# A graph network's first attention layer: leaky function before the mask, and one of four turned tiles copied by VectorE

**Profiler page.** The page is one execution under the profiler, slowest core; times in us unless marked ns, Lnnn a source line. Parts: engine busy times, 40 slices in busy tenths (PEclk is TensorE's granted clock), DMA queues, the critical chain, the costliest instruction groups (busy, mean ns, idle before and its releaser), DMA issues. The chain is left out here.

```text
span 1141.5 us, 23007 instructions
## 1 busy us (share of the span) xinstructions
PE 1057.2 (93%) x7149; PEld 758.6 (66%) x7181; DVE 694.6 (61%) x1739; ACT 453.4 (40%) x1139; POOL 428.1 (38%) x347
## 2 busy tenths in 40 slices
PE   4999978889999999999769999999999989999998
PEld 3444457677887887887546676676666845954883
DVE  8849879836125134133367888888878748714753
ACT  3010049733023023122135666666666416711650
POOL 5777777024271280460045455455455100000000
PEclk9999989999999999999868999999999989999999
DMA  8010000032032122120046666666555120000000
GB/s 281 14 43 9 10 10 8 0 111 74 2 109 73 37 73 73 37 73 0 5 129 168 165 177 179 165 166 161 147 152 150 36 74 1 1 1 0 2 1 37
DMA packets 66717, 84.29 MB, mean 74 GB/s; under 512 B 37938, under 2 KB 41074, under 8 KB 66419
## 3 DMA queue, kind: packets, MB, share of 16 engines
q0 software_dynamic: 15616, 39.34, 12.8%
q1 hardware_dynamic: 51058, 44.43, 12.8%
HBM read 78.29 MB, written 5.44 MB: 73 GB/s over the span
## 5 line engine op out<-in xcount | busy, mean ns | idle before, releaser
L1177 PEld LDWEIGHTS bank<-msg,ohy 128*64 128x64 f32 x1440 | 156.8, 138 | 46.5 <-issue 46.5
L1068 POOL DMA_INDIRECT shared<-xup_dram,rb x144 | 136.8, 950 | 124.3 <-DVE msg L1369 78.2
L1177 PE MATMUL bank<-msg,ohy 128*64 128x128 f32 x1440 | 178.5, 278 | 2.2 <-issue 2.1
L1180 PE MATMUL bank<-msg,ohy 128*64 128x128 f32 x1440 | 178.6, 278 | 0.0
L1180 PEld LDWEIGHTS bank<-msg,ohy 128*64 128x64 f32 x1440 | 156.8, 138 | 0.0
L1271 ACT ACTIVATE ohy<-oh,rb 128x64 f32<-128x64 f32 x576 | 146.5, 335 | 20.1 <-PE bank L1180 18.3
L294 POOL DMA_INDIRECT records<-rec,pos_i x128 | 136.0, 1063 | 41.1 <-issue 41.1
L1369 DVE TENSOR_TENSOR msg<-bank,shared 128x768 f32<-128x768 f32 x144 | 136.4, 947 | 0.0
L336 PE MATMUL bank<-ohs,ohd 128*128 128x512 bf16 x480 | 109.3, 379 | 4.9 <-DVE ohs L529 3.2
L336 PEld LDWEIGHTS bank<-ohs,ohd 128*128 128x128 bf16 x512 | 49.9, 98 | 64.6 <-DVE ohs L529 4.2
L172 POOL TENSOR_SCALAR wA_hi<-stage 128x2048 fp32r<-128x2048 f32 x7 | 13.4, 1920 | 165.7 <-PE bank L736 165.7
(11 more groups left out here) (277 smaller groups left out, 2256.4 us busy)
## 6 DMA issues: line engine op xcount, KB each, us to landing
w_sb<-in_L_gnn_W_dram SPq DMA_DIRECT2D x12, 512.0 KB
stage<-in_L_gnn_Wq_dram SPq DMA_DIRECT2D x4, 1024.0 KB, 5.2
stage<-in_L_gnn_Wk_dram SPq DMA_DIRECT2D x4, 1024.0 KB, 7.3
stage<-in_L_gnn_Wv_dram SPq DMA_DIRECT2D x4, 1024.0 KB, 5.1
stage<-in_L_gnn_Wskip_dram SPq DMA_DIRECT2D x4, 1024.0 KB, 5.0
stage<-in_L_gnn_Wlin_dram SPq DMA_DIRECT2D x4, 1024.0 KB, 5.3
shared<-xup_dram,rb POOLq DMA_INDIRECT x144, 3.6
records<-rec,pos_i POOLq DMA_INDIRECT x128
```

Of the source, the lines that this page charges most:

```text
L1068: pool.indirect_dma_start(sg[:, i, :], None, xup_dram.ap()[:, :], bass.IndirectOffsetOnAxis(ap=rb[:, b, i, R_SRC:R_SRC + 1].bitcast(I32), ...
L1177: pe.matmul(bank[0:GW, col * MUL:(col + 1) * MUL], rows[:, y, :], m[:, blk, :], start=(k == 0 and n in (0, 4)), stop=(k == FT - 1 and n >= ...
L1180: mm = pe.matmul(bank[GW:P, col * MUL:(col + 1) * MUL], rows[:, y, :], m[:, blk, :], start=(k == 0 and n == 0), stop=(k == FT - 1 and n == ...
```

**Old kernel.**

| | before |
|---|---|
| time, median of 3 runs | 1145.66 us (1139.87 to 1146.82) |
| profiled execution, time | 1143.28 us |
| profiled execution, span | 1141.5 us |
| PE busy (TensorE matmul) | 1057.2 us (93%) |
| DVE busy (VectorE) | 694.6 us (61%) |
| ACT busy (ScalarE) | 453.4 us (40%) |
| POOL busy (GpSimd) | 428.1 us (38%) |
| mask and maximum of the first layer (L595), 32 times | first at 155.5 us, last at 218.3 us |

**Reference program.**

```python
mask = zeros((n, n), bool).at[src, dst].set(True)             # n = 512
xh  = einsum('hoi,ni->hno', W, x)                             # 8 heads of 64
s_j = einsum('hno,ho->hn', xh, a[:, :64])
s_i = einsum('hno,ho->hn', xh, a[:, 64:])
e   = where(mask[None], s_i[:, :, None] + s_j[:, None, :], 0.0)
att = softmax(where(e >= 0, e, 0.2 * e), axis=2)
out = einsum('hij,hjo->hio', att, xh)
```

**Change tried.** VectorE applies the leaky function to the whole sum first (`leaky`, into `esc`), then the mask with the running maximum (`score`, into `lsc`); the maximum then only has to be negated (`negated`), and the leaky function on the maximum is gone. The copy of the turned tile 0 of each head goes from ScalarE to VectorE (`evacuate`), with a semaphore of its own; it stands at the end of the step c = 1. TensorE waits for whichever engine copies the tile (`evacuated`).

```diff
+                    def evacuated(h, c):
+                        if c == 0:
+                            pe.wait_ge(s_xTd, h + 1)
+                        else:
+                            pe.wait_ge(s_xTc, h * 3 + c)
...
                     def turn(h, c):
                         pe.wait_ge(s_ex, h * 4 + c + 3)
-                        pe.wait_ge(s_xTc, h * 4 + c + 1)
+                        if c >= 2:
+                            evacuated(h, c - 2)
+                        elif not isinstance(h, int) or h:
+                            evacuated(h - 1, c + 2)
...
                     def neighbours(h, c):
-                        pe.wait_ge(s_xTc, h * 4 + c + 3)
+                        evacuated(h, c)
                         pe.wait_ge(s_y, h * 4 + c + 1)
...
                     def exp_step(h, c):
                         act.wait_ge(s_nm, h * 4 + c + 1)
+                        if c == 2:
+                            act.wait_ge(s_xT, h * 4 + 1)
...
                         for c in range(NB):
                             exp_step(h, c)
-                            if c:
+                            if c > 1:
                                 evac_step(h, c - 1)
-                            elif not first:
+                            elif c == 0 and not first:
                                 evac_step(h - 1, NB - 1)
...
+                    def leaky(h, c):
+                        dve.wait_ge(s_ts, h * 4 + c + 5)
+                        dve.scalar_tensor_tensor(esc[:, c % 2, :], tsum[:, c % 2, :], 0.2, tsum[:, c % 2, :],
+                                                 ALU.mult, ALU.max).then_inc(s_em, 1)
+
                     def score(h, c):
-                        dve.wait_ge(s_ts, h * 4 + c + 5)
-                        dve.sem_inc(s_gate_dve, 1)
-                        dve.tensor_tensor_reduce(esc[:, c % 2, :], tsum[:, c % 2, :], maskT[:, c, :], 1.0, -3.0e38,
-                                                 ALU.mult, ALU.max, emx[:, c % 2:c % 2 + 1]).then_inc(s_em, 1)
-
-                    def leaky(h, c):
                         dve.wait_ge(s_em, h * 4 + c + 3)
                         dve.wait_ge(s_ex, h * 4 + c + 1)
-                        dve.scalar_tensor_tensor(nmx[:, c:c + 1], emx[:, c % 2:c % 2 + 1], 0.2,
-                                                 emx[:, c % 2:c % 2 + 1], ALU.mult, ALU.max).then_inc(s_lm, 1)
-                        dve.scalar_tensor_tensor(lsc[:, c % 2, :], esc[:, c % 2, :], 0.2, esc[:, c % 2, :],
-                                                 ALU.mult, ALU.max)
+                        dve.sem_inc(s_gate_dve, 1)
+                        dve.tensor_tensor_reduce(lsc[:, c % 2, :], esc[:, c % 2, :], maskT[:, c, :], 1.0, -3.0e38,
+                                                 ALU.mult, ALU.max, emx[:, c % 2:c % 2 + 1]).then_inc(s_lm, 1)
+
+                    def negated(h, c):
                         dve.wait_ge(s_lm, h * 4 + c + 1)
-                        dve.tensor_scalar(nmx[:, c:c + 1], nmx[:, c:c + 1], -1.0, None, ALU.mult).then_inc(s_nm, 1)
+                        dve.tensor_scalar(nmx[:, c:c + 1], emx[:, c % 2:c % 2 + 1], -1.0, None, ALU.mult).then_inc(s_nm, 1)
+
+                    def evacuate(h):
+                        dve.wait_ge(s_xT, h * 4 + 1)
+                        dve.wait_ge(s_o, h * 4 + 1)
+                        dve.tensor_copy(exT[:, 0, :, :].rearrange("p g n -> p (g n)"), ps[2][:, :]).then_inc(s_xTd, 1)
...
                             if not (last and c == NB - 1):
-                                score(*ahead)
+                                leaky(*ahead)
                             if not (first and c < 2):
                                 result(*behind, 0)
                             if not (last and c == NB - 1):
-                                leaky(*ahead)
+                                score(*ahead)
+                            if not (last and c == NB - 1):
+                                negated(*ahead)
                             if not (first and c < 2):
                                 result(*behind, 1)
+                            if c == 1:
+                                evacuate(h)
                             if c == 0 and not last:
                                 diagonal(h + 1)
```

More of the change, by code:

```diff
@@ L228, in graph_kernel @@
             s_t0, s_t0c, s_xh, s_xhc, s_zero = (sem(n) for n in ("s_t0", "s_t0c", "s_xh", "s_xhc", "s_zero"))
-            s_mT, s_mTc = sem("s_mT"), sem("s_mTc")
+            s_mT, s_mTc, s_xTd = sem("s_mT"), sem("s_mTc"), sem("s_xTd")
             s_v0, s_diag, s_sjb, s_ts, s_em, s_ex = (sem(n) for n in ("s_v0", "s_diag", "s_sjb", "s_ts", "s_em", "s_ex"))
@@ L410, in _ @@
                     mm.then_inc(s_bTp, 1)
-                    pe.wait_ge(s_xTc, 4 * H0 + 2)
+                    evacuated(H0 - 1, NB - 1)
+                    evacuated(H0 - 1, 0)
                     for c in range(NB):
@@ L417, in _ @@
                     act.sem_inc(s_ts, 4)
-                    act.sem_inc(s_xTc, 2)
                     act.sem_inc(s_ex, 2)
@@ L629, in head @@
                             if not (last and c == NB - 1):
-                                leaky(*ahead)
+                                score(*ahead)
+                            if not (last and c == NB - 1):
+                                negated(*ahead)
                             if not (first and c < 2):
                                 result(*behind, 1)
+                            if c == 1:
+                                evacuate(h)
                             if c == 0 and not last:
                                 diagonal(h + 1)
+                    leaky(0, 0)
                     score(0, 0)
-                    leaky(0, 0)
+                    negated(0, 0)
                     head(0, first=True)
```

**Predicted.** The prediction took VectorE to set the pace in the first layer's attention heads. It summed 1.8 us for seven heads (12.6 us) and 0.6 us for the last to about 13 us, giving 1159 us, range 1150 to 1166 us.

**Effect.** Slower: a run takes 3.1% more time than it did.

The changed kernel takes 1180.93 us (median of 4 runs, 1180.22 to 1181.43) against 1145.44 us for the kernel before: a ratio of 1.0307, 95% interval 1.0278 to 1.0336. It is slower by 35.5 us, outside the predicted range.

The account below looks back on a forecast made before the run.

Parts of the forecast that it names:

- one copy at a late place, 1.8 us per head, 13 us in all: First-layer heads: VectorE's late copy delays matmuls, broadcast, sum and next tile; 1.8 us for seven heads, 0.6 us for the last.
- The way to the other side: First-layer heads: broadcast not held up, so 5.1 us and 2.7 us saved outweigh eight copies (5.5 us); about 1143 us.
- leaky function, masked maximum and negation in direct succession cost zero to 0.1 us per tile: VectorE, each tile: negation waits for the maximum's read with no large operation in between; zero to 0.1 us lost, an estimate.
- the small operation saves at most 0.08 us per tile: VectorE, each tile: removing the 0.16 us operation wins at most 0.08 us, as the large one behind starts only 0.08 us later.
- way to 1143 us: First-layer heads, broadcast not held up: 0.16 us saved 32 times and seven 0.39 us waits outweigh eight copies.
- not the limit: ScalarE in the heads: one copy of 0.58 us per head leaves it, but it does not set the pace.

**Why the prediction was wrong.**

The prediction was 1159 us, 13 us slower than before, and the kernel took 1180.93 us, 35.5 us slower. The direction and one mechanism were right; two of its steps failed.

**The main cause.** The loss sits in the eight attention heads of the first layer, 74.2 us long before and 108.3 us after. VectorE's copy of the turned tile stands too late in its order, and TensorE stands still for it, 2.55 us in a head, before the matmuls that precede the next head's broadcast. TensorE's granted clock is lower as well, 0.74 up to 190 us and 0.77 in the heads after that, where it was 0.85 and 1.00 before (1.00 is 2.4 GHz, the lower level is 1.2 GHz, and a figure between them is a mean), and the broadcast takes 2.02 us in place of 1.08. With nothing moved but this copy, from the end of its step to the start, the changed kernel took 1163.57 us: 17.4 of the 35.5 us. The second cause is the new order on VectorE: alone, with all four copies left on ScalarE, it took 1158.08 us, 1.30% (1.04 to 1.57%) above the kernel before.

**The step "one copy at a late place, 1.8 us per head, 13 us in all": right in its chain and, at full clock, in its size.** The prediction held that the copy would end 1.8 us later than ScalarE's and that matmuls, broadcast, sum and VectorE's next tile would all follow. The trace shows just that chain: after the copy the neighbour matmuls, then the broadcast, then a wait of 2.24 us for the sum, in place of 0.39 us. With the copy moved and the old order of VectorE's operations, these matmuls started 3.26 us after the diagonal in place of 1.36, 1.9 us later. When TensorE was given unneeded matmuls in its wait, a head of the changed kernel at a clock of 1.00 took 11.2 us; a head of the reordering alone at that clock took 9.44 us, 1.8 us less. Over all heads this is less sharp: the kernel with the unneeded matmuls took 12.0 us more than the reordering alone in the heads of the profiled executions, and 8.1 us more in the medians (1166.18 and 1158.08 us). One slip in the working had no effect: by its own terms VectorE's next tile starts at 190.7 (188.90 and 1.8), not near 190.4 as it said, and it took 1.8 us per head all the same. The way to the other side, in which the broadcast is not held up, did not come about.

**The step left out: TensorE's clock.** The prediction took the neighbour matmuls and the broadcast at their lengths of before (0.93 us to the broadcast's start, 1.08 us for it). It put a stall into the order of an engine that was busy for 7.12 of the 8.00 us of a head, and never asked what the stall does to the clock. Measured, the clock was 1.00 in a steady head before and 0.74 and 0.87 in two heads after. With the unneeded matmuls alone added, the time fell from 1180.93 to 1166.18 us, 14.8 us, and the heads by 11.6 us. Less idle and not less work brought this back. The Trainium skill says in "TensorE: Matmul & The Clock Gate", Part 1, that "the default state is throttled, and activity releases the throttle"; by that rule, filling the wait must raise the clock, and the trace agrees (0.77 to 0.94).

The long stall is not the only thing that lowers the clock. With the reordering alone TensorE never waited longer than 0.7 us at a time in the heads, and one head still ran at 0.74 and took 10.57 us in place of 9.44; with the copy at its earlier place the clock was 0.76 and 0.81, though the wait for it was at most 0.4 us. So a low clock came with shorter waits too, and what sets it in these heads was not run apart. The copy moved alone, in the old order of VectorE's operations, cost 20.8 us (1164.99 against 1144.18 us), 7.8 us above the 13 us forecast. Its clock of 0.71 and 0.80 points the same way, but its wait was not filled in any run.

**The step "leaky function, masked maximum and negation in direct succession cost zero to 0.1 us per tile": mis-sized.** Together with the small operation saved, the reordering costs 0.44 us per tile in the row (2.20 against 1.76 us), 10.5 us over the heads and 13.9 us in the medians. The prediction named the right thing, a wait with no large operation to hide it, and gave it a size without a row. With the reordering alone the masked maximum starts 0.96 us after the leaky function, and 0.67 us when it doesn't need its output; the negation starts 0.73 us after the masked maximum, and 0.60 us when it takes an older maximum; the result operation starts 0.31 us after the negation, and 0.07 us when the negation had nothing to wait for. The three differences, 0.29, 0.13 and 0.24 us, make up the 0.67 us, but for rounding, between a tile of 2.20 us and one of 1.53 us without these waits. The kernel with these waits cut, in which the masked maximum reads the sum and the negation takes the maximum of the tile before, keeps the same operations and took 1144.28 us, ratio 0.9980 (0.9958 to 1.0002): all of the reordering's loss was gone.

Here the Trainium skill points the other way: "VectorE: DVE Perf Modes", section "The DRAIN you can't avoid", has it, from a chain of copies, that a semaphore between chained operations costs nothing extra, and its section "Rules for kernel authors" advises to "Minimize op *count*, not sems". This case has one operation fewer per tile and is slower, and the same count with fewer waits on the operation just ahead is 13.8 us faster, so the measurement decides against it for such waits.

**The step "the small operation saves at most 0.08 us per tile": right, and even that is not seen in the time.** With only this operation taken out of the kernel before, a tile took 1.68 us in place of 1.76, and the ratio was 1.0005 (0.9989 to 1.0021): the time won on VectorE turns into a longer wait for ScalarE's sum, 5.5 us in place of 4.7 us from 165 to 215 us. The prediction's way to 1143 us counted the full 0.16 us 32 times, against its own bound.

**The sum.** The two parts of the change measured apart, 13.9 us for the reordering and 20.8 us for the late copy, make 34.7 us beside the 35.5 us of the change; in the heads 10.5 and 22.8 us make 33.3 us beside 34.1 us. The 14.8 us that the unneeded matmuls gave back lie within these parts and are not added to them. ScalarE's 0.58 us per head did not show as a gain. In the changed kernel ScalarE was busy for 7.01 of the 12.96 us of a head. Before, it was nearly as full as VectorE (7.47 and 7.50 of 8.00 us), so that "not the limit" holds there only narrowly.

**What to carry to other kernels.**

When a copy moves to another engine, look for what stands behind its consumer in that consumer's order; here the broadcast for the next head stood there, and placing the same copy 2.2 us earlier was worth 17.4 us. A stall on a nearly saturated TensorE can cost twice, as it did here: once as the wait and once as the matmuls behind it at the lower clock; read both from rows. On VectorE, fewer operations are no gain where each one now needs the result of the one just ahead: here two such waits, and the operation behind them, cost 0.67 us per tile, four times the 0.16 us operation that they replaced.

**What the runs showed of the hardware.**

- VectorE overlaps the start of an operation with the end of the one before it when the wait is already met: the masked maximum started 0.07 us after a reciprocal that takes 0.15 us. Where it waits for the leaky function, which stands just ahead of that reciprocal, its start lies open: 0.36 us after the same reciprocal (201.76 to 202.12).
- The start behind a wait can lie open as well. The result operation waits for nothing of the negation, yet started 0.31 us after it when the negation had waited for the maximum just ahead of it, and 0.07 us after it when not. No run changed this one wait alone.
- Adding 2 matmuls of 128x512 per head to TensorE, 16 in all, made the changed kernel 14.8 us faster.
- The stage ahead of the heads, the same in all kernels, ended 1.7 us later in several profiled executions, that of the kernel without its small operation among them. After the change its first 30 us ran at a clock of 0.94, before at 1.00. A difference of that size between single profiles is therefore not put down to the change here.
